# Token scan: read coefficients stored in eight transfers, chunk loops written over pairs of chunks

### What is the reference?

```python
def step(carry, tok):
    slots, St = carry
    q = tok @ sb_wq + sb_bq
    a = jax.nn.softmax(jnp.einsum('bd,bnd->bn', q, slots) / scale, -1)
    read = jnp.einsum('bn,bnd->bd', a, slots)
    slot_out = read @ sb_wo + sb_bo
    ...
    slots = (1 - g) * slots + g * (a[..., None] * wr[:, None, :])
    ...
    for l in range(2):
        ...
        o = jnp.einsum('bhij,bhj->bhi', Sl, qh).reshape(-1, H)
        xh = _ln(xh + o @ dn_wo[l] + dn_bo[l], dn_lng[l], dn_lnb[l])
    ...
    slots = (1 - g2) * slots + g2 * supd
    out = slot_out + xh @ op_w + op_b
    return ((slots, St), out)
(_, _), ys = jax.lax.scan(step, (slots0, St0), jnp.swapaxes(x, 0, 1))
```

### Which lines change?

The 32 stores of one chunk's `reads` to `kappa`, one for each group `j`, kind `k` and index `i`, become eight, one for each `j` and `k`, each with four slots of the tile; the same bytes go to the same places. The loop over chunks on SyncE, TensorE, ScalarE and VectorE becomes a loop of four passes whose body holds two chunks, one behind the other, with `c = two * 2 + odd`; the body itself is as before, only further indented. The counts that are waited for follow: 9 transfers of `reads` a chunk in place of 33, and the chains of VectorE and ScalarE count two chunks in one pass.

```diff
-                with sp.Fori(0, Z.CHUNKS) as c:
+                with sp.Fori(0, Z.CHUNKS // 2) as two:
+                    for odd in range(2):
+                        c = two * 2 + odd
...
-                    for j in range(J):
-                        for k in range(2):
-                            for i in range(CH // J):
-                                slot = 2 + 2 * i + 1 - k
-                                sp.dma_start(mem.kappa[k][bass.ds(c * CH + J * i + j, 1), :, bass.ds(c * CH, CH)].rearrange("s b t -> (s b) t"),
-                                             reads[B * j:B * j + B, slot, :]).then_inc(S["reads_stored"], 16)
+                        for j in range(J):
+                            for k in range(2):
+                                sp.dma_start(mem.kappa[k][bass.ds(c * CH, CH), :, bass.ds(c * CH, CH)].rearrange("(i j) b t -> j b i t", j=J)[j, :, :, :],
+                                             reads[B * j:B * j + B, 3 - k::2, :]).then_inc(S["reads_stored"], 16)
...
-                sp.wait_ge(S["reads_stored"], 16 * 33 * Z.CHUNKS + 1)
+                sp.wait_ge(S["reads_stored"], 16 * 9 * Z.CHUNKS + 1)
...
-                with pe.Fori(0, Z.CHUNKS) as c:
+                with pe.Fori(0, Z.CHUNKS // 2) as two:
+                    for odd in range(2):
+                        c = two * 2 + odd
...
-                with act.Fori(0, Z.CHUNKS) as c:
-                    step.enter(c, CH * 7)
+                with act.Fori(0, Z.CHUNKS // 2) as two:
+                    step.enter(two, 2 * CH * 7)
+                    for odd in range(2):
+                        c = two * 2 + odd
...
-                with dve.Fori(0, Z.CHUNKS) as c:
-                    step.enter(c, PER)
+                with dve.Fori(0, Z.CHUNKS // 2) as two:
+                    step.enter(two, 2 * PER)
+                    for odd in range(2):
+                        c = two * 2 + odd
...
-                            dve.wait_ge(S["reads_stored"], c * (16 * 33) + 1)
+                                dve.wait_ge(S["reads_stored"], c * (16 * 9) + 1)
...
-                    step.leave(Z.CHUNKS)
+                    step.leave(Z.CHUNKS // 2)
```

More of the change, by code:

```diff
@@ new lines, in _ @@
+                with sp.Fori(0, Z.CHUNKS // 2) as two:
+                    for odd in range(2):
+                        c = two * 2 + odd
+                        sp.wait_ge(S["l0_copied"], c + 1)
+                        sp.dma_start(mem.l0, l0_stage[:, :]).then_inc(S["l0_stored"], 16)
+                        sp.wait_ge(S["l0_stored"], c * 16 + 16 + 1)
+                        for g in range(4):
+                            sp.dma_start(l0[8 * g:8 * g + 8, :, :], mem.l0[32 * g:32 * g + CH, :].rearrange("t (q n) -> q t n", q=B // 4)).then_inc(S["l0_loaded"], 16)
+                        sp.wait_ge(S["part_ready"], c * CH + 1)
+                        for j in range(J):
+                            sp.dma_start(pairs[B * j:B * j + B, :, :], mem.pairs[bass.ds(c * CH, CH), :, j, bass.ds(c * (CH // J), CH // J)].rearrange("t b i -> b t i")).then_inc(S["pairs_loaded"], 16)
+                        for g in range(4):
+                            sp.dma_start(rows[32 * g:32 * g + CH, :, :], mem.wrow[bass.ds(c * CH, CH), 8 * g:8 * g + 8, :]).then_inc(S["rows_loaded"], 16)
+                        for tau in range(CH):
+                            t = c * CH + tau
+                            sp.wait_ge(S["row_stored"], t + 1)
+                            load(t + 3, (tau + 3) % 4)
+                            sp.wait_ge(S["u_ready"], t + 1)
+                            sp.dma_start(mem.urow[bass.ds(t, 1), :, :].rearrange("t b d -> (t b) d"), u_stage[:, tau, :]).then_inc(S["u_stored"], 16)
+                        sp.wait_ge(S["u_stored"], c * 256 + 256 + 1)
+                        for g in range(4):
+                            sp.dma_start(rows[32 * g + CH:32 * g + 2 * CH, :, :], mem.urow[bass.ds(c * CH, CH), 8 * g:8 * g + 8, :]).then_inc(S["rows_loaded"], 16)
+                        sp.wait_ge(S["snapped"], c + 1)
+                        for j in range(J):
+                            sp.dma_start(mem.coef.rearrange("(k j) b n -> j b k n", j=J)[j, :, :, :],
+                                         snap[B * j:B * j + B, :, :, :].rearrange("b c i n -> b (c i) n")).then_inc(S["coefs_stored"], 16)
+                        sp.dma_start(mem.keep, snap_k[:, :]).then_inc(S["keep_stored"], 16)
+                        sp.wait_ge(S["coefs_stored"], c * 64 + 64 + 1)
+                        for g in range(4):
+                            sp.dma_start(coefs_T[32 * g:32 * g + 32, :, N * g:N * g + N], mem.coef[:, 8 * g:8 * g + 8, :]).then_inc(S["coefs_loaded"], 16)
+                        sp.wait_ge(S["keep_stored"], c * 16 + 16 + 1)
+                        sp.dma_start(keep_all[:, :, :].rearrange("d b n -> d (b n)"), mem.keep.rearrange("(a b) n -> a (b n)", a=1).to_broadcast([SD, B * N])).then_inc(S["keep_loaded"], 16)
+                        sp.wait_ge(S["reads_done"], c * CH + CH)
+                        for j in range(J):
+                            for k in range(2):
+                                sp.dma_start(mem.kappa[k][bass.ds(c * CH, CH), :, bass.ds(c * CH, CH)].rearrange("(i j) b t -> j b i t", j=J)[j, :, :, :],
+                                             reads[B * j:B * j + B, 3 - k::2, :]).then_inc(S["reads_stored"], 16)
+                        sp.dma_start(mem.kdelta[:, bass.ds(c * CH, CH)], reads[0:B, DELTA, :]).then_inc(S["reads_stored"], 16)
@@ new lines, in _ @@
+                with pe.Fori(0, Z.CHUNKS // 2) as two:
+                    for odd in range(2):
+                        c = two * 2 + odd
+                        pe.wait_ge(S["coefs_loaded"], c * 64 + 1)
+                        pe.wait_ge(S["rows_loaded"], c * 128 + 1)
+                        pe.wait_ge(S["base_p_ready"], c * 2 + 1)
+                        pe.wait_ge(S["base_n_ready"], c * CH + 1)
+                        pe.wait_ge(S["rT_copied"], c + 1)
+                        for g in range(4):
+                            for q in range(2):
+                                mm = pe.matmul(outer[g][:, 256 * q:256 * q + 256], rows[:, 2 * g + q, :], coefs_T[:, 2 * g + q, :], start=True, stop=True)
+                            mm.then_inc(S["outer_done"], 1)
+                        pe.wait_ge(S["q_chunk_ready"], c + 1)
+                        pe.wait_ge(S["base_ready"], c * 4 + 4)
+                        for b in range(B):
+                            g, q = b // 8, b % 8
+                            mm = pe.matmul(bank[4][32 * g:32 * g + 32, N * q:N * q + N], q_chunk[:, b, :], base_T[:, b, :], start=True, stop=True)
+                        mm.then_inc(S["l0_in_psum"], 1)
+                        for p in range(B // 2):
+                            mm = pe.matmul(bank[5 + p // 8][:, p % 8 * H:p % 8 * H + H], base_T[:, 2 * p:2 * p + 2, :].rearrange("d b n -> d (b n)"), bp_w[:, :], start=True, stop=True)
+                            if p % 8 == 7:
+                                mm.then_inc(S["base_p_in_psum"], 1)
+                        early(c * CH, live(0))
+                        pe.wait_ge(S["a_T_ready"], c + 1)
+                        for tau in range(CH):
+                            t = c * CH + tau
+                            if tau == 0:
+                                pe.wait_ge(S["base_p_ready"], c * 2 + 3)
+                            pe.wait_ge(S["rstd2_ready"], t + 1)
+                            for h in range(2):
+                                pe.matmul(XT_[H * h:H * h + H, :], in_rep[tau % 4][:, Z.XH:Z.XH + H], eighth[:, :], start=True, stop=False)
+                            for j in range(J):
+                                pe.matmul(bank[2][B * j:B * j + B, 0:QB + H], first[:, :], from_b[:, j, 0:QB + H], start=True, stop=False)
+                            pe.wait_ge(S["aK_ready"], t + 1)
+                            for h in range(2):
+                                mm = pe.matmul(AK[64 * h:64 * h + 64, tau, :], aK[0:B, :], core.ident[0:B, h:B:2], start=True, stop=True)
+                            mm.then_inc(S["aK_in_psum"], 1)
+                            rows_of_xo(t, tau)
+                            pe.wait_ge(S["w2K_T_ready"], t + 1)
+                            for p in range(B // 2):
+                                half = slice(H * (p % 2), H * (p % 2) + H)
+                                pe.matmul(XT_[half, 2 * p:2 * p + 2], base_p[:, p, :], w2K_T[:, 2 * p:2 * p + 2], start=False, stop=False)
+                            pe.wait_ge(S["kap_ready"], t + 1)
+                            pe.wait_ge(S["row_p_ready"], t + 1)
+                            for i in range(live(tau)):
+                                half = slice(H * (i % 2), H * (i % 2) + H)
+                                row = row_p[:, i, :] if i else in_rep[tau % 4][:, Z.WRP:Z.WRP + H]
```

(220 more changed lines are left out.)

283 lines of the change are left out of this document (removed).

### Where does the old version spend its time?

The page is one execution under the profiler, slowest core; times in us unless marked ns, Lnnn a source line. Parts: engine busy times, 40 slices in busy tenths (PEclk is TensorE's granted clock), DMA queues, the critical chain, the costliest instruction groups (busy, mean ns, idle before and its releaser), DMA issues. The chain is left out here.

```text
span 5741.9 us, 99590 instructions
## 1 busy us (share of the span) xinstructions
PE 3460.7 (60%) x30334; PEld 2547.7 (44%) x30335; DVE 3199.0 (56%) x12081; ACT 1487.8 (26%) x6136; POOL 537.8 (9%) x629
## 2 busy tenths in 40 slices
PE   6773104999234666757676666767576588208860
PEld 4442003776122554545454554545454456106640
DVE  3335422554453878868687878868685543621111
ACT  2221001333121323323232323323232254102210
POOL 0000471000661000000000000000000000040022
PEclk8886557999665555555555555555555587559985
DMA  5102113222321010010101010010101000014431
GB/s 162 45 0 75 40 49 90 77 78 81 105 88 39 17 31 18 19 30 17 32 17 32 17 31 19 19 30 17 32 17 55 32 1 0 1 37 121 134 104 30
DMA packets 357848, 264.06 MB, mean 46 GB/s; under 512 B 92452, under 2 KB 310741, under 8 KB 355349
## 3 DMA queue, kind: packets, MB, share of 16 engines
q1 hardware_dynamic: 341031, 225.31, 13.8%
q0 software_dynamic: 16384, 33.59, 2.0%
HBM read 161.64 MB, written 97.62 MB: 45 GB/s over the span
## 5 line engine op out<-in xcount | busy, mean ns | idle before, releaser
L1443 PE MATMUL banks<-scan_prod_e,scan_same_b 128*128 128x64 f32 x1728 | 402.1, 425 | 120.9 <-DVE scan_prod_e L1673 120.3
L1443 PEld LDWEIGHTS banks<-scan_prod_e,scan_same_b 128*128 128x128 f32 x1728 | 378.1, 330 | 170.2 <-DVE scan_prod_e L1673 170.2
L2062 POOL MEMSET mha_head<- 128x8 f32 x1 | 0.1, 104 | 2806.3 <-POOLq L80 2806.3
L1511 PEld LDWEIGHTS banks<-scan_w2K_T,scan_base_p 128*64 128x64 f32 x4096 | 229.1, 224 | 49.1 <-ACT scan_w2K_T L1627 36.8
L1511 PE MATMUL banks<-scan_w2K_T,scan_base_p 128*64 128x2 f32 x4096 | 240.0, 247 | 0.0
L2534 DVE COPY experts_y<-banks 128x256 f32<-128x256 f32 x64 | 27.2, 425 | 327.6 <-PE banks L2492 327.6
L842 PE MATMUL banks<-w_up,experts_xT 128*128 x576 | 209.1, 445 | 0.3 <-DVE experts_xT L881 0.3
L1462 PE MATMUL banks<-ident,scan_no 32*16 32x32 f32 x2048 | 77.6, 230 | 214.6 <-DVE scan_no L1803 214.0
L1656 ACT COPY scan_oT<-banks 128x32 f32<-128x32 f32 x256 | 47.5, 185 | 599.2 <-PE banks L1462 599.2
L642 POOL DMA_INDIRECT dispatched<-dispatch_stage,dispatch_put x192 | 197.3, 1028 | 57.4 <-issue 57.4
L2517 ACT ACTIVATE experts_hT<-banks,experts_b1T 128x256 f32<-128x256 f32 x256 | 107.4, 471 | 350.6 <-PE banks L2479 349.1
(11 more groups left out here) (634 smaller groups left out, 9420.6 us busy)
## 6 DMA issues: line engine op xcount, KB each, us to landing
scan_in_rep<-record SPq DMA_DIRECT2D x524, 64.2 KB, 1.9
experts_w<-in_L_ffn_w_dram SPq DMA_DIRECT2D x128, 256.0 KB, 2.9
experts_x<-dispatched SPq DMA_DIRECT2D x288, 64.0 KB, 1.8
results<-experts_y SPq DMA_DIRECT2D x288, 64.0 KB, 1.6
dispatched<-attn_zeros SPq DMA_DIRECT2D x1, 16384.0 KB, 59.9
record<-scan_in_rec SPq DMA_DIRECT2D x8, 1028.0 KB, 4.1
dispatched<-attn_zeros SPq DMA_DIRECT2D x1, 8192.0 KB, 88.1
scan_keep_all<-keep SPq DMA_DIRECT2D x8, 1024.0 KB, 6.6
```

The costliest lines, as they stand in the source:

```text
L1443: mm = pe.matmul(A_, same_b[:, :], prod_e[:, i, :], start=i == 0, stop=i == last - 1)
L1511: pe.matmul(XT_[half, 2 * p:2 * p + 2], base_p[:, p, :], w2K_T[:, 2 * p:2 * p + 2], start=False, stop=False)
```

### How fast was the old version?

| what | value |
|---|---|
| median of 3 runs | 5757.58 us (5735.37 to 5762.1) |
| profiled execution, its own time | 5743.58 us |
| its span in the profile | 5741.9 us |
| VectorE busy over the span | 3199.0 us (56%) |
| TensorE busy over the span | 3460.7 us (60%) |
| stores of `reads` to `kappa` | 256, 2.0 KB each, 1.4 us median to landing |
| stores of `l0_stage` | 8, 256.0 KB each, 2.2 us median to landing |
| VectorE, 270 us in the midst of a chunk (2165 to 2435) | 229.81 us busy |
| VectorE, 49 us at a turn of chunks (2436 to 2485) | 20.29 us busy |

### What happened to the run time?

New time over old: 0.9889, so faster.

The kernel takes 5691.74 us (median of 4 runs, 5679.33 to 5700.24), against 5759.84 us for the kernel before, now also the median of 4. The ratio is 0.9889, with a 95% interval of 0.986 to 0.9918: about 64 us less, and 47 to 81 us by the interval (the two medians lie 68.1 us apart). The profiled execution took 5692.37 us. Three single executions of this study, one of the kernel before and two of kernels of the experiments, took some 3% longer, and the ratios leave them out.

A forecast was written before the change was run, and what follows sets the result against it. The token scan was taken to hang, at chunk turns, on SyncE's order of issues; some 44 us of waits, 8.5 us at the scan's end and 2 us of jumps sum to near 55 us, giving 5702 us, range 5675 to 5726 us.

The forecast's parts named there:

- eight stores take 5.0 us: SyncE at a chunk turn: eight stores at the old price take 5.0 us, ending nine microseconds before the staged tile is ready.
- some 44 us of the 61.0 us of waits fall away: VectorE's eight waits at chunk turns: some 44 us of 61.0 us go; seven turns keep about 15 us, the first 2.
- at the scan's end 8.5 us go: End of the scan: 16.80 us of stores start at 4384.10, ScalarE's last copy ends at 4393.9; some 8.5 us go.
- the jumps back that four of seven turns lose: Chunk turns: four of seven lose their jump back, bounded by the wide load of the kept factors; 2 us in all.
- The rival: Loop: one more 35 ns register operation per wait, 134 us added, 55 us taken, 5837 us; slower by over 0.5% 0.04.
- four times the pieces in each store could stretch an issue: SyncE's eight stores: each has four times the pieces, which could stretch an issue, but nine microseconds are to spare.

### Why was the prediction right, and which term was too small?

The main cause of the shorter time is SyncE's order of issue at the turn from one chunk to the next. Before, SyncE issued 32 small stores of the reads for 18.4 to 20.0 us, then jumped back to the start of its loop, and only then stored the logits, which at one turn ScalarE had finished 8.4 us earlier; VectorE stood still until these came back, 61.0 us over eight chunks. With the eight stores alone, and the old loop, these waits fell to 14.1 us and the scan (from the first store of logits to the next stage's load of `kdelta`, in one trace each) from 2585.32 to 2527.49 us, 57.8 of the 64.1 us that the whole change takes from it. With the 32 stores unchanged in form and number but issued by GpSimd, the waits fell to 15.2 us and the scan to 2531.92 us. So it was not the transfers themselves that cost there, with 32 of them still made and 1.1 us of waits more than with eight; that they stood in front of the logits' store did.

Point by point:

- Forecast: eight stores take 5.0 us, and SyncE is through nine microseconds before the tile of logits. They take 3.7 to 5.0 us. At one turn SyncE was done at 2439.01 and the tile at 2448.85.
- Forecast: some 44 us of the 61.0 us of waits fall away, and near 2 us stay in each chunk. 46.8 us fell, and 14.2 us stayed, 1.8 us a chunk.
- Forecast: at the scan's end 8.5 us go, until ScalarE's last copy bounds it. From the last load of the kept factors (`keep_all`, by which VectorE multiplies the old base) to the next stage's load of `kdelta` it went from 24.78 to 16.07 us, 8.7 us less, and the next stage's first load now follows ScalarE's last copy by 1.26 us, where it followed by 9.96 us. The two times named for this term give less: from the copy's end at 4393.9 to the end of the 32 stores at 4400.9 it is 7.0 us. The rest is the 2.99 us from there to the next stage's first load, less the 1.26 us that stay.
- Forecast: the jumps back that four of seven turns lose are worth 2 us in all, since the load of the kept factors bounds those turns. This step failed in size. Between the kernel with the eight stores alone and the changed kernel, which differ by the loop alone, the scan falls from 2527.49 to 2521.25 us, 6.2 us. The load was taken as a fixed bound, and it is not: in the changed kernel VectorE starts on the kept factors 4.5 to 5.3 us after the load's issue in the four turns without a jump, and 6.4 to 6.6 us after it in the three with one; with the eight stores alone, where every turn has its jump, it is 6.2 to 6.8 us. Over those four turns VectorE starts 5.7 us sooner in sum, nearly the whole 6.2 us.
- The sum was 55 us and the forecast 5702 us. Measured are 64 us by the ratio of 0.9889, and a median of 5691.74 us. The scan's own 64.1 us are the two large terms (46.8 and 8.7), the jumps (6.2), and 2.4 us that I did not trace further. That the ratio's 64 us meet these 64.1 us so closely is in part luck: the ratio's interval is 47 to 81 us, and in the two profiled executions the stages behind the scan differ by 15.4 us.
- The rival: the longer loop costs one more register operation in every wait. It did not: such a wait shows one operation of 35 ns before and after, and from the logits' store to the chunk's load of the kept factors it is 299.98 to 300.46 us before and 299.73 to 300.27 us after.
- Forecast: four times the pieces in each store could stretch an issue, with time to spare. The median went from 352 to 375 ns each. They land 3.4 us after issue in place of 1.4, and no wait on them shows among VectorE's waits in the scan.

The jump alone was worth more where SyncE was still the last. With the loop of pairs and the 32 stores kept, the scan fell by 21.5 us, not by the 8 to 14 us that I expected of that run: each of four turns lost not only some 2.6 us behind the stores but also some 2.5 us within them (16.13 us for 32 stores in a turn without a jump, 18.60 us in one with). Beside the eight stores only 6.2 of those 21.5 us remain, as SyncE is then no longer last. The two parts of the change therefore overlap, 57.8 and 21.5 us singly and 64.1 us together.

The Trainium skill says in "DMA: Bandwidth & Descriptors", section "Issuing engines are not separate DMA queues", that starting transfers from several engines saves only the issuing sequencer's time, which it calls usually small against the transfer. The run with the 32 stores issued by GpSimd bears out the first half: that time alone was worth 53.4 us of the scan. A single issue is small here, some 0.6 us against 1.4 us to landing, but 32 in a row took 18.4 to 20.0 us ahead of a store on which VectorE hung.

### What carries over to other kernels?

Look at a transfer on the critical path from the side of its issue: if the tile that it stores was ready long before, ask what the issuing engine did in between, and move that behind it, to another engine, or into fewer instructions. The gain ends where the data, not the queue, is last: with the stores of a turn made sixteen in place of 32, in the old loop, the kernel took 0.9901 of the time before, with eight 0.9906, the same within the measurement. And where two changes shorten the same wait, their gains do not add up: here 57.8 us from the stores and 21.5 us from the loop became 64.1 us together.

### What did the runs show of the hardware?

Here a loop's jump back costs more than the gap that it leaves on one engine. TensorE's first products of a chunk in the changed kernel, at a turn with a jump and at one without (timeline):

```profile
2439.10 5.16 PE L1482 MATMUL banks<-scan_coefs_T,scan_rows 128*128 128x256 f32 x16 [5.05 <-issue]
...
2751.44 5.99 PE L1482 MATMUL banks<-scan_coefs_T,scan_rows 128*128 128x256 f32 x16 [1.89 <-ACT rT_all L1588]
```

With the jump TensorE sat idle for 5.05 us, for which the profile names nothing but its own issue; without it, 1.89 us for ScalarE's copy. In the three turns with the jump the load of the kept factors lands 6.3 to 6.5 us after its issue, in the four without it 4.5 to 5.3 us. With the loop of pairs and 32 stores, SyncE's stores take 18.3 to 19.5 us with the jump and 16.1 to 16.8 us without. VectorE can be held as well: with the eight stores in the old loop, at one turn the load landed 5.6 us after its issue, but VectorE started on it at 6.70 us, and the profile names its own issue as the end of its 5.38 us of idle time. The traffic of the two kinds of turn, in the first 15 us from that load's issue, in the kernel with the loop of pairs and 32 stores (queues: packets, MB, share; without the jump first):

```profile
q8 instruction: 1, 0.02, 0.4%
q14 instruction: 2, 0.02, 0.3%
...
q8 instruction: 3, 0.05, 1.3%
q14 instruction: 4, 0.03, 0.7%
```

Seven packets of instructions are moved in these 15 us with the jump, three without it. The Trainium skill says in "Runtime: NRT & Kernel Launch", section "Instruction fetch mechanics", that a taken branch to a page that is not at hand forces a fetch before the engine can go on; TensorE's 5.05 us and the additional packets agree with that. That these fetches are also what delays the load and the stores was not tried and stays open.
